# A routed expert layer: the block table with one expert per partition, down weights rounded ahead of the rows, expert blocks written out, and multiplies into a free bank

### Which function is being tuned?

```python
logits = x @ gate_w.T                       # 8 experts
topk_w, topk_i = top_k(softmax(logits), 2)
topk_w = topk_w / (topk_w.sum(-1) + 1e-20) * 2.5
g = silu(x @ w_gate[e]) * (x @ w_up[e])     # 256 -> 352, each expert e
y = sum over the two experts of topk_w * (g @ w_down[e])   # 352 -> 256
y = y + (silu(x @ sw_gate) * (x @ sw_up)) @ sw_down        # shared, 704 wide
```

### Which lines change?

`NBLK` becomes 135. The table is computed with expert e on partition e: TensorE turns the counts to 8 partitions (`count`), sums the blocks before each expert with a triangular matrix (`count_blocks`), and, by four products of one row with 8 x 135 comparisons, finds each block's expert and row (`look_up`). DVE's parts get shorter and move: `blocks_of_experts` before `hidden` of chunk 2, `experts_reached` before chunk 3, `finish_table` before chunk 4. On PE, `count_blocks` stands behind the gate and up products of chunk 3 and `look_up` behind those of chunk 5.

The first two parts of the down weights are rounded and subtracted on DVE, before the first rows; ACT rounds only the third part, also before the rows. All blocks on PE, ACT and DVE are written out, and PE loads each expert's number once, behind the products of the block before. Behind the last shared product PE issues 18 multiplies of 512 columns into bank 0, whose result nothing reads.

```diff
-        NBLK = BLOCKS + 1
+        NBLK = BLOCKS
...
+                step_on(dve, ending, nc.vector.tensor_scalar(cum[:, 6:7], numbers[:, NBLK + 1:NBLK + 2], float(E - 1), None, ALU.is_ge))
...
-                    e.iota(grid_i[:, NBLK:], pattern=[[1, E]], base=0, channel_multiplier=0).then_inc(ffn_consts, 1)
+                    e.iota(grid_i[:, NBLK:NBLK + 1], pattern=[[0, 1]], base=0, channel_multiplier=REGION)
+                    e.iota(grid_i[:, NBLK + 1:NBLK + 2], pattern=[[0, 1]], base=0, channel_multiplier=1)
+                    e.iota(grid_i[:, NBLK + 2:NBLK + 3], pattern=[[0, 1]], base=0, channel_multiplier=-1).then_inc(ffn_consts, 1)
...
+                    def blocks_of_experts():
                         dve.wait_ge(counted, 1)
+                        link(ending, e.tensor_scalar(cum_i[:, :], count_out, float(P - 1), None, ALU.add))
                         link(ending, e.tensor_scalar(cum_i[:, :], cum_i[:, :], P.bit_length() - 1, None, ALU.logical_shift_right))
+                        e.tensor_copy(blocks_own, cum_i[:, :]).then_inc(blocks_known, 1)
+                    def experts_reached():
+                        dve.wait_ge(counted, 2)
+                        e.tensor_copy(blocks_before, before_out)
+                        link(ending, e.tensor_tensor(blocks_upto, before_out, blocks_own, ALU.add))
+                        e.tensor_scalar(reached_by[:, 0, :], block_no, blocks_before, None, ALU.is_ge)
+                        e.tensor_scalar(reached_by[:, 1, :], block_no, blocks_upto, None, ALU.is_ge)
+                        e.scalar_tensor_tensor(row_start, blocks_before, -float(P), region_of, ALU.mult, ALU.add)
+                        link(ending, e.tensor_scalar(spare_end, blocks_upto, -float(P), float(E * REGION), ALU.mult, ALU.add))
+                        link(ending, e.tensor_tensor(spare_end, spare_end, is_last, ALU.mult))
+                        e.tensor_tensor(row_end, spare_end, row_start, ALU.subtract).then_inc(blocks_known, 1)
                     def finish_table():
+                        dve.wait_ge(counted, 3)
+                        e.scalar_tensor_tensor(table[:, 0, :], block_no[0:1, :], float(P), row_out, ALU.mult, ALU.add)
+                        e.tensor_copy(table[:, 1, :], expert_out).then_inc(table_ready, 1)
...
-                        for n, part in ((2, first_blocks), (3, experts_of_blocks), (4, rows_of_blocks), (5, finish_table)):
+                        blocks_of_experts()
+                        hidden(dve, m, 2, h_f)
+                        hidden_low(dve, m, 2, h_f, h_h, h_l)
+                        experts_reached()
+                        hidden(dve, m, 3, h_f)
+                        hidden_low(dve, m, 3, h_f, h_h, h_l)
+                        finish_table()
+                        for n in (4, 5):
                             hidden(dve, m, n, h_f)
-                            part()
                             hidden_low(dve, m, n, h_f, h_h, h_l)
...
-                        e.matmul(SM[0][:, 0:E], all_ones[:, :], member[:, :], start=True, stop=True).then_inc(counted, 1)
+                        e.matmul(count_out, member[:, :], all_ones[:, 0:1], start=True, stop=True).then_inc(counted, 1)
+                    def count_blocks():
+                        pe.wait_ge(blocks_known, 1)
+                        e.matmul(before_out, before[0:E, 0:E], blocks_own, start=True, stop=True).then_inc(counted, 1)
+                    def look_up():
+                        pe.wait_ge(blocks_known, 2)
+                        for out_, begins, ends in ((expert_out, number, number_off), (row_out, row_start, row_end)):
+                            e.matmul(out_, begins, reached_by[:, 0, :], start=True, stop=False)
+                            op = e.matmul(out_, ends, reached_by[:, 1, :], start=False, stop=True)
+                        op.then_inc(counted, 1)
...
                             gate_up(pe, m, n, rT_h, rT_l)
+                            if n == 3:
+                                count_blocks()
+                            if n == 5:
+                                look_up()
                             shared_down(pe, m, n - 2, h_h, h_l)
...
# ACT, expert stage
+                    act.wait_ge(down_in, 16 * FCE)
+                    act.wait_ge(hl_ready, FCS * HALF)
+                    e.activation(wd_h[0:fe[LATE], LATE, :, :], wd_f[0:fe[LATE], LATE, :, :], ACT.Copy).then_inc(down_high, 1)
                     rows_high(0, 0)
                     rows_high(1, 1)
-                    act.wait_ge(down_in, 16 * FCE)
-                    act.wait_ge(table_ready, 1)
-                    act.wait_ge(h_used, FCS * HALF)
-                    act.wait_ge(stage_split, CHUNKS)
-                    for n in range(FCE):
-                        e.activation(wd_h[0:fe[n], n, :, :], wd_f[0:fe[n], n, :, :], ACT.Copy).then_inc(down_high, 1)
...
-                    for b in range(4):
-                        step(b, b % 2)
-                    with act.Fori(1, NBLK // 2 - 2) as j:
-                        for u in range(2):
-                            step(2 * j + u + 2, u, j)
-                    for b in range(NBLK - 2, NBLK + 1):
+                    for b in range(NBLK + 1):
                         step(b, b % 2)
...
# DVE, expert stage
-                    rows_low(0, 0)
-                    rows_low(1, 1)
-                    for n in range(FCE):
-                        dve.wait_ge(down_high, n + 1)
-                        e.tensor_tensor(wd_l[0:fe[n], n, :, :], wd_f[0:fe[n], n, :, :], wd_h[0:fe[n], n, :, :].bitcast(f32),
-                                        ALU.subtract).then_inc(down_low, 1)
+                    dve.wait_ge(down_in, 16 * FCE)
+                    for n in range(LATE):
+                        hi, lo, raw_ = down_part(n)
+                        if n == 1:
+                            dve.wait_ge(stage_split, CHUNKS)
+                        link(e.tensor_copy(hi, raw_))
+                        e.tensor_tensor(lo, raw_, hi.bitcast(f32), ALU.subtract).then_inc(down_low, 1)
+                    rows_low(0, 0)
+                    rows_low(1, 1)
+                    dve.wait_ge(down_high, 1)
+                    hi, lo, raw_ = down_part(LATE)
+                    e.tensor_tensor(lo, raw_, hi.bitcast(f32), ALU.subtract).then_inc(down_low, 1)
...
# PE, expert stage
+                    for n in (FCS - 2, FCS - 1):
+                        pe.wait_ge(*gates2.read(HALF - 1, f"g{n}"))
+                    for _ in range(18):
+                        e.matmul(psum[0][:, :], wsd_h[:, 0, 0:P], ws_h[:, 0, 0:4 * P], start=True, stop=True)
                     pe.wait_ge(table_ready, 1)
                     pe.wait_ge(stage_split, CHUNKS)
...
+                    chosen = {0: expert_of(0)}
+                    def step(b, u):
+                        if b < NBLK:
+                            block_gate_up(b, u, chosen[b])
+                        if b + 1 < NBLK:
+                            chosen[b + 1] = expert_of(b + 1)
+                        if b + 2 < NBLK:
+                            turn_rows(b + 2, u)
+                        if 1 <= b <= NBLK:
                             turn_hidden(b - 1, 1 - u)
+                        if b >= 2:
+                            down(b - 2, u, chosen.pop(b - 2))
...
-                    with pe.Fori(0, NBLK // 4 - 1) as j:
-                        chosen = {}
-                        for m in range(2, 6):
-                            step(4 * j + m, m % 2, m, j, chosen)
-                    for b in range(NBLK - 2, NBLK + 2):
+                    for b in range(NBLK + 2):
+                        if b == 2:
+                            pe.wait_ge(down_low, FCE)
```

More of the change, by code:

```diff
@@ L170, in sandwich_kernel @@
         R = 4
-        assert NBLK % 2 == 0 and CHUNKS == SEQS
+        assert CHUNKS == SEQS
         phase = ExitStack()
@@ L220, in sandwich_kernel @@
         chunk_in = sb("chunk_in", [P, 2 * F])
-        line = sb("line", [1, 3, NBLK])
-        cum_i = sb("cum_i", [P, E], i32)
-        LONG = words(ws_h, oh_all, name_store, ws_l, table, lg_all, weight, member, counts, grid_i, numbers,
+        reached_by = sb("reached_by", [E, 2, NBLK])
+        cum_i = sb("cum_i", [E, 1], i32)
+        LONG = words(ws_h, oh_all, name_store, ws_l, table, lg_all, weight, member, grid_i, numbers,
             iota_i, cum, wd_l, wsd_h, wsd_l, rows_a)
@@ L1967, in sandwich_kernel @@
             with shared:
-                work, row = (arena[0:1, k * NBLK * E:(k + 1) * NBLK * E].rearrange("a (b x) -> a b x", x=E) for k in range(2))
                 LAST_CHUNK = 2 * T * D + C * S - 2 * F
-                assert 2 * NBLK * E <= LAST_CHUNK
+                blocks_own, blocks_before, blocks_upto, row_start, spare_end, row_end, is_last = (cum[:, k:k + 1] for k in range(7))
+                block_no, region_of, number, number_off = (
```

(29 more changed lines are left out.)

117 lines of the change are left out of this document (32 added, 85 removed).

### Where does the old version spend its time?

One profiled execution on the slowest core, in us unless ns is written; L12 is line 12 of the kernel. 1 busy time (PEld: TensorE's weight loads), 2 busy tenths in 40 slices (PEclk: granted clock), 3 DMA queues, 4 the chain that ended last, 5 costly groups with the idle time before them and its releaser, 6 DMA issues.

```text
span 1866.6 us, 41227 instructions
## 1 busy us (share of the span) xinstructions
PE 1748.8 (94%) x13058; PEld 1428.6 (77%) x13059; DVE 1262.0 (68%) x3090; ACT 996.1 (53%) x2316; POOL 931.9 (50%) x1117
## 2 busy tenths in 40 slices
PE   5999999999999999997999996999999999989997
PEld 3666666666666666655898886999999999978886
DVE  7778888888888888776666775433333333358787
ACT  2566666776677766665333334444444444435554
POOL 3455555555555555554478765555555555511101
PEclk9899999999999999998999998999999999999999
DMA  6655556665556566533444322222222222257775
GB/s 120 99 78 89 103 103 121 115 102 105 102 103 97 101 112 115 92 78 119 123 89 99 71 47 58 72 75 83 69 76 72 71 73 73 67 178 197 198 209 101
DMA packets 164308, 189.38 MB, mean 101 GB/s; under 512 B 41953, under 2 KB 122146, under 8 KB 164162
## 3 DMA queue, kind: packets, MB, share of 16 engines
q1 hardware_dynamic: 136786, 142.92, 36.7%
q0 software_dynamic: 25072, 43.67, 9.2%
q10 hardware_dynamic: 2304, 0.93, 0.3%
HBM read 85.00 MB, written 51.53 MB: 73 GB/s over the span
## 4 chain that ended last, share of the span: by engine, by line
PE 70%; DVE 8%; ACT 7%; issue 6%; POOL 4%; SPq 3%; DMA 1%; ACTq 1%; POOLq 0%; DVEq 0%
PE bank L497 5%; PE bank L499 5%; PE bank L498 5%; PE bank L1634 5%; PE bank L2480 5%; PE bank L2482 4%; PE bank L2481 4%; PE bank L1691 4%; PE bank L1656 4%; PE bank L1636 3%; ACT prob L1072 3%; PE bank L1635 3%; PE bank L2501 2%; PE bank L2502 2%; PE bank L1678 2%
## 5 line engine op out<-in xcount | busy, mean ns | idle before, releaser
L924 POOL TENSOR_SCALAR_AFFINE_SELECT prob<-prob 128x512 f32<-128x512 f32 x256 | 162.8, 636 | 379.5 <-ACT prob L1072 379.5
L1072 ACT ACTIVATE prob<-bank 128x512 f32<-128x512 f32 (+1 forms) x512 | 248.8, 539 | 103.6 <-PE bank L1678 100.9
L2380 DVE TENSOR_TENSOR b_h<-b_h,bank 128x352 f32<-128x352 f32 x136 | 70.8, 521 | 297.7 <-ACT b_h L2326 297.7
L2302 POOL DMA_INDIRECT y_scratch<-b_y,names x136 | 134.5, 989 | 187.4 <-ACT b_y L2337 183.5
L1397 DVE COPY_PREDICATED bank<-from_prev,bank 128x512 f32<-128x512 int32 x192 | 133.0, 693 | 96.0 <-PE bank L1656 92.0
L1400 DVE TENSOR_REDUCE row_max<-bank 128x4 f32<-128x512 f32 x256 | 177.3, 693 | 25.8 <-PE bank L1656 18.4
L2480 PE MATMUL bank<-wgu_h,bxT_h 128*128 x544 | 182.6, 336 | 1.4 <-DVE bxT_l L2375 0.9
L2326 ACT ACTIVATE b_h<-bank 128x352 f32<-128x352 f32 x136 | 63.0, 463 | 215.5 <-PE bank L2482 215.5
L2481 PE MATMUL bank<-wgu_l,bxT_h 128*128 x544 | 177.1, 325 | 0.0
L2482 PE MATMUL bank<-wgu_h,bxT_l 128*128 x544 | 177.0, 325 | 0.0
L2296 POOL DMA_INDIRECT bx<-xn_scratch,names x136 | 131.9, 970 | 58.0 <-issue 39.9
(11 more groups left out here) (351 smaller groups left out, 5250.6 us busy)
## 6 DMA issues: line engine op xcount, KB each, us to landing
kS<-qk_h SPq DMA_DIRECT2D x128, 128.0 KB, 3.9
qS<-qk_h SPq DMA_DIRECT2D x128, 128.0 KB, 5.8
f_y<-y_scratch SPq DMA_DIRECT2D x16, 1024.0 KB, 8.8
x_in<-in_L_attn_x_dram SPq DMA_DIRECT2D x16, 512.0 KB, 6.1
kS<-qk_l SPq DMA_DIRECT2D x64, 128.0 KB, 4.9
qS<-qk_l SPq DMA_DIRECT2D x64, 128.0 KB, 6.6
x_res<-in_L_attn_x_dram SPq DMA_DIRECT2D x16, 512.0 KB, 3.9
out_dram<-x_res SPq DMA_DIRECT2D x16, 512.0 KB, 5.0
```

The lines of the kernel that those rows point to most:

```text
L924: op = e.affine_select(out=own, in_=own, compare_op=ALU.is_gt, fill=0.0, base=0, pattern=[[0, HG], [1, P]], channel_multiplier=-1)
L1072: e.activation(prob[:, u % SLOTS, 2 * hp:2 * hp + 2, 0:w], src[:, :, 0:w], ACT.Exp, scale=SCALE).then_inc(keyed.frees[hp], 1)
L2302: e.indirect_dma_start(out=y_dram, out_offset=bass.IndirectOffsetOnAxis(ap=b_names[:, b, 1:2], axis=0), in_=b_y[:, b % 2, :], in_offset=No ...
```

### How fast was the old version?

| what | us |
|---|---|
| median of 3 runs | 1870.39 |
| the runs, lowest to highest | 1868.39 to 1872.06 |
| the profiled execution, its own time | 1868.33 |
| its span, first to last instruction | 1866.6 |
| PE busy in the span | 1748.8 (94%) |
| DVE busy | 1262.0 (68%) |
| ACT busy | 996.1 (53%) |
| POOL busy | 931.9 (50%) |

### What did the forecast say?

PE, busy 94% of the span, was taken as the bound, with name transfers limiting the passage into the experts. 13.55 + 2.4 - 0.2 = 15.75 us off 1870.39 gave 1854.6; range 1851 to 1857.5, 8 in 10 within 1849 to 1863.

### What happened to the run time?

The kernel now needs 0.68% less time.

The changed kernel takes 1856.28 us in the median (11 runs, 1850.45 to 1864.15), the kernel before 1868.72 on the same chip: ratio 0.9932, interval 0.9918 to 0.9946, which is 10 to 15 us less. The forecast was 15.75 us less, and 1854.6. The profiled execution has a span of 1855.3 us against 1866.6, 11.3 less.

A forecast was written before the change was run, and what follows sets the result against it.

The forecast's parts named there:

- One block less, blocks written out: PE's expert stage: 135 blocks instead of 136, every step 3.55 us instead of 3.634 on average; 13.55 us less.
- Rival 1: PE's expert stage: the pace stays 3.634 us, as waits in PE's queue break it; 1864.6 us, chance 0.13.
- Instruction supply: Fetching the written-out expert code for PE: one packet every 12.4 us, costed at nothing.
- Rival 2: PE's queue in the written-out blocks: PE stands for each instruction packet, 56 us, slower at 1911 us; chance 0.05.
- The table: Passage into the experts: table ready at 1125.2 us, last shared result stored at 1132.3, 2.4 us earlier.
- Setup 0.2: End of attention: two short iotas and one linked DVE step, estimated to cost 0.2 us.
- S: Issue of the last shared result's store on the sync engine, which starts the later names; forecast 1132.3 us instead of 1134.71.
- rival 3: The passage gains nothing: finish_table's wait and slow low parts hold the store back; 1857 to 1858.5 us, chance 0.17.
- The name list decides: Passage: names issued after the last shared store fix blocks 4 and 16; both passage parts together gain only 2.4 us.
- Down weights ahead: Passage: rounding before the first rows removes PE's 3.16 us wait for DVE, but the list of names hides the gain.
- Free multiplies: Passage: 18 multiplies into a free bank, 4.7 us of PE from about 1130 us; effect on the time nothing.

The follow-up runs named there:

- experiment 1: Kernel before with only its three loops written out (136 blocks, old table, old rounding); ratio 0.9960 to the kernel before.
- 8: Changed kernel with 136 blocks in place of 135, all else as changed; ratio 0.9945 to the kernel before.
- 2: Changed kernel with the names of blocks 4 to 55 waited for in four smaller groups in place of two; 1850.87 us, ratio 0.9910.
- 3: Changed kernel with the rounding of the down weights put back behind the first rows; 1855.01 us, ratio 0.9927.
- 4: Changed kernel with both smaller name groups and the rounding of the down weights put back behind the rows; 1852.22 us, ratio 0.9919.
- 5: Changed kernel without the 18 multiplies into a free bank; 1855.07 us, ratio 0.9926.
- 6: Changed kernel with smaller name groups, down-weight rounding put back behind the rows, and no multiplies into a free bank; 1855.90 us, ratio 0.9923.

### Why was the prediction right, and where it was off?

The forecast was 1.7 us under the measured median; the gain was forecast at 15.75 and came to 11.3 us in the profiled execution. By the medians the gain is 12.4 us, 3.3 short of the forecast; that the two times lie closer is luck, since the kernel before, whose median the forecast took as 1870.39, has 1868.72 in the comparison. (By its own terms the forecast's range would be 1851.6 to 1858.2, not 1851 to 1857.5; the measured time lies in both.) The account of the 4.45 us: block 16 is turned 0.30 us earlier instead of 2.2; the steps from it to the last block take 420.88 us instead of 418.9; from the last rows to the end it is 236.2 against 235.7.

**One block less, blocks written out: right, the block a little less.** 3.553 us for each of 117 steps against the 3.55 taken, and no longer fourth step. That the loop and not the loads alone broke the pace is shown by experiment 1. The forecast's ground for 3.55 was misread: in the trace before, steps of the loop hold two loads or none (by the time of issue), not one or two, and the long step is not the one with the branch but the third with two loads behind it. A branch of 208 ns and a register step of 68 are 0.28 us per four steps, and (3.630 - 3.553) x 4 = 0.31 went; but 0.50 us of other register steps went as well, so the share of the branch is open. Rival 1 is out. The block was worth about 3.0 us and not 3.55 (8), which is the 0.6 behind the last rows.

**Instruction supply: right at nothing.** 32 packets in 398 us are the 12.4 us per packet that the forecast worked out. The Trainium skill gives TensorE 128 KB of instructions in lines of 16 KB (Advanced Engine Details and Errata, ISA Cache). The trace agrees with the line, 0.52 MB in 32 packets. The written-out stage is fetched all along, but PE pays nothing for it: 398.00 of 398.00 us busy. Rival 2 is out.

**The table: the size right, its worth not.** From G the store came 2.1 us earlier (9.63 against 11.74, and 9.6 to 9.8 in all kernels with the new table). The look-up took 0.92 for the four matmuls against 1.0 taken, and the table was ready at 1125.86 against 1125.2. But the last gate-and-up product itself came 0.96 us later than before. Of that, 0.34 lies in the last chunk: from its first position matmul to G it is 12.10 us in eight traces with the new table and 11.76 in three with the old. The rest is less than executions differ by at this place. "Setup 0.2" covers neither. So S moved by 1.15. At block 16 the whole passage was then worth 0.3 us, which is rival 3's result, though not by its way: the store did come earlier, and the list took it back.

**The name list decides: right as a mechanism, and it is the step that was mis-sized.** Block 4's gather came 15.52 us behind the store, as forecast. Block 16's rows were put at S + 63.77; they came at S + 64.62, and in the experiments with the old groups between 63.76 and 65.20: the sync engine issues a name every 1.09 us, but some take 1.2 to 1.7. And the forecast counted a restart at half clock at block 4, where PE waited only 0.22 us, but none at block 16, where its own numbers had PE stand 0.1 to 1.5 us. PE was ready at 1194.9 and stood 3.24 us; 1.6 more went in the step of 5.15 behind it. With smaller groups (2) 5.7 us came back in the trace; 4.0 if the comparison is with 8, less its 3.0 for the block, where no clock was lost. This term, 0.85 and 1.6, with the 1.05 by which S fell short, is 3.5 of the 4.45 us; the rest is 0.4 in the steps and 0.6 behind the last rows.

**Down weights ahead: right at nothing, for half a reason.** The forecast had the list hide the gain. It does (3), but where the list is out of the way the traces show no gain either (4): what PE no longer waits for DVE, it waits for the first two gathers. The forecast weighed DVE beside GpSimd's last chunk and not beside GpSimd's gathers. The Trainium skill names this (SBUF — State Buffer, section SBUF: two separate sides): a DMA issued by GpSimd needs GpSimd to write its descriptors, and a VectorE operation that holds the port pair which both share locks it out until the operation ends. The trace agrees for the first gather, which ended 0.12 us behind DVE's copy, at 2.90 us in place of 0.95 to 1.01; the second ended 0.83 behind DVE's subtraction. In all four kernels with DVE's work there (changed, 2, 5, 8) these two take 2.73 to 3.25 us, in the other seven 0.95 to 1.01.

**Free multiplies: right here, not in general.** They were worth nothing (5) because block 16 waits for names. With the names out of the way the kernel without them is 2.1 us later at block 16 and 1.0 at the end, in one trace (6); 0.4 us of that can be put down to them, the rest is open.

### What carries over to other kernels?

When a stage gets faster, look at who was just early enough before: here a wait for 40 transfers at once, harmless at 0.67 us, took back 4 to 6 of some 16 us, and asking for the first few apart gave it back. Work moved into an idle stretch of one engine has to be checked against the engine that works beside it: the idle time of DVE was the time in which GpSimd issued its gathers. And a loop's cost is read from the times of successive rounds, not from the share of busy time, which stood near 100% before and after.

### What did the runs show of the hardware?

GpSimd's indirect gathers took 0.95 to 1.01 us to issue alone and 2.53 to 3.25 beside DVE's copies and subtractions of 2048 elements between SBUF tiles. Stops of PE of about the same length at the same place (2.94, 3.08, 3.10 and 3.24 us) left the granted clock at 1.00 twice and at 0.50 to 0.53 twice, and one of 1.90 us (3) was followed by 0.67; the step behind these stops took 0.06 to 2.65 us more than 3.55. What decides it is not settled by these runs. The list of 40 names, issued by one queue, took up to 1.4 us more in one trace than in another with the same groups (63.76 to 65.20 from the store to block 16, six traces). A compare-and-branch on PE's queue took 207 to 208 ns.
